# Retention, second routed feed forward, last attention and last feed forward: norms and gates by parts, loops unrolled, the last weights made aside

**Trace summary.** The page is one execution under the profiler, slowest core; times in us unless marked ns, Lnnn a source line. Parts: engine busy times, 40 slices in busy tenths (PEclk is TensorE's granted clock), DMA queues, the critical chain, the costliest instruction groups (busy, mean ns, idle before and its releaser), DMA issues.

```text
span 1552.9 us, 36796 instructions
## 1 busy us (share of the span) xinstructions
PE 1360.0 (88%) x14262; PEld 849.5 (55%) x14354; DVE 1007.0 (65%) x2478; ACT 886.3 (57%) x1460; POOL 788.2 (51%) x729
## 2 busy tenths in 40 slices
PE   5999999997799999999789899869776978999938
PEld 3566666665567777777434344336653654444415
DVE  4777877787844444446488988767755345667653
ACT  4677777764679999999444444322332324555512
POOL 5677787775669999988553343123111004433200
PEclk9999999999899999999799999979986997999968
DMA  8000000000112110001001100000000000000000
GB/s 266 2 9 8 8 9 9 1 16 28 32 32 93 34 38 27 27 27 62 4 31 32 62 32 29 1 27 1 3 3 1 1 7 8 5 9 5 2 0 27
DMA packets 26079, 39.55 MB, mean 25 GB/s; under 512 B 7060, under 2 KB 13112, under 8 KB 25432
## 3 DMA queue, kind: packets, MB, share of 16 engines
q1 hardware_dynamic: 25368, 35.58, 7.1%
q0 software_dynamic: 576, 2.10, 0.7%
HBM read 38.72 MB, written 1.05 MB: 26 GB/s over the span
## 4 chain that ended last, share of the span: by engine, by line
PE 67%; DVE 21%; issue 5%; ACT 4%; POOL 2%; DMA 1%; SPq 0%; POOLq 0%; DVEq 0%; ACTq 0%
PE bank L1835 10%; PE bank L1776 9%; PE bank L821 5%; DVE sbuf L966 4%; PE bank L2317 4%; PE bank L1273 3%; PE bank L759 3%; PE bank L2304 2%; PE bank L775 2%; PE bank L1342 2%; PE bank L2059 2%; PE bank L1323 2%; PE bank L1365 2%; DVE sbuf L333 2%; DVE sbuf L983 2%
## 5 line engine op out<-in xcount | busy, mean ns | idle before, releaser
L1786 ACT ACTIVATE sbuf<-bank,sbuf 128x512 f32<-128x512 f32 (+1 forms) x512 | 322.8, 684 | 28.4 <-PE bank L1776 16.4
L1806 POOL TENSOR_TENSOR sbuf<-sbuf 128x512 f16<-128x512 f32 x256 | 304.6, 1198 | 54.7 <-ACT sbuf L1786 53.6
L1835 PEld LDWEIGHTS bank<-sbuf 128*128 128x128 f16 x3072 | 193.8, 98 | 66.7 <-issue 7.2
L313 POOL TENSOR_TENSOR sbuf<-sbuf 128x2 f32<-128x2 f32 (+2 forms) x31 | 32.1, 1034 | 369.9 <-DVE sbuf L308 369.9
L1835 PE MATMUL bank<-sbuf 128*128 128x128 f16 x3072 | 214.2, 220 | 6.3 <-DVEq L1923 6.3
L1776 PE MATMUL bank<-sbuf 128*128 128x512 f16 x768 | 207.9, 380 | 0.0
L966 DVE TENSOR_REDUCE sbuf<-bank 128x4 f32<-128x1024 f32 x128 | 156.3, 1221 | 74.1 <-PE bank L775 61.8
L1236 POOL TENSOR_TENSOR sbuf<-sbuf 128x512 f16<-128x512 f32 x128 | 148.0, 1177 | 71.4 <-ACT sbuf L1452 71.1
L1918 DVE SCALAR_TENSOR_TENSOR sbuf<-bank,sbuf 128x128 f32<-128x128 f32 x256 | 71.7, 341 | 164.2 <-PE bank L1835 163.9
L717 POOL TENSOR_TENSOR sbuf<-sbuf 128x512 f16<-128x512 f32 x64 | 66.5, 1040 | 157.1 <-ACT sbuf L891 157.1
L821 PE MATMUL bank<-sbuf 128*32 128x256 f32 x2048 | 138.4, 389 | 1.6 <-ACT sbuf L911 1.6
(11 more groups left out here) (292 smaller groups left out, 2704.5 us busy)
## 6 DMA issues: line engine op xcount, KB each, us to landing
sbuf<-w SPq DMA_DIRECT2D x32, 256.0 KB, 2.9
sbuf<-bias_t SPq DMA_DIRECT2D x4, 1024.0 KB, 11.2
sbuf<-ctx_t SPq DMA_DIRECT2D x24, 128.0 KB, 3.2
sbuf<-bias_q POOLq DMA_DIRECT2D x4, 512.0 KB, 11.0
sbuf<-mask_t SPq DMA_DIRECT2D x8, 256.0 KB, 2.7
sbuf<-bias_t SPq DMA_DIRECT2D x8, 256.0 KB, 3.0
sbuf<-mask_q SPq DMA_DIRECT2D x8, 256.0 KB, 3.6
sbuf<-bias_q SPq DMA_DIRECT2D x8, 256.0 KB, 4.1
```

What stands on the lines that cost most here:

```text
L1786: last = act.activation(to, bank[u % 4][:, :], ACT.Gelu, bias=b1[u // U][:, u % FT0:u % FT0 + 1], scale=1 / SCALE)
L1806: g.tensor_tensor(hid16[1][:, u % BUFS, :], hid[:, u % 4, :], hid16[0][:, u % BUFS, :], ALU.subtract)\
L1835: last = pe.matmul(bank[4 + out_no % 2][:, j * P:(j + 1) * P], hid16[h][:, u % BUFS, j * P:(j + 1) * P], w2_16[p][:, w, f * D:(f + 1) * D] ...
```

**Old kernel.**

| what | value |
|---|---|
| median of 3 runs | 1555.14 us (1554.28 to 1558.17) |
| the profiled execution | 1554.71 us, span 1552.9 us |
| PE, DVE, ACT, POOL busy | 1360.0, 1007.0, 886.3, 788.2 us |
| mean granted clock of TensorE | 0.947 of full speed |
| chain that ended last, by engine | PE 67%, DVE 21%, issue 5%, ACT 4%, POOL 2% |

**Task.**

```python
x = x + _L2_xattn_ref(_layernorm(x, axis=-1), ctx_1024, ctx_1024)
x = x + _L2_ffn_ref(_layernorm(x, axis=-1), L2_ffn_gate_w, L2_ffn_w1, L2_ffn_w2, L2_ffn_sfc1, L2_ffn_sfc2, L2_ffn_sfc3)
x = x + _L3_xattn_ref(_layernorm(x, axis=-1), ctx_1024, ctx_1024, mask_Bx1xSxS2_if1, L3_xattn_Wq, ...)
x = x + _L3_ffn_ref(_layernorm(x, axis=-1), L3_ffn_fast_b, L3_ffn_w_fc, L3_ffn_w_proj, L3_ffn_u, L3_ffn_v, L3_ffn_gate)

# L2 attention: a retention, 16 heads of 8, q and k rotated, D a causal decay
scores = jnp.einsum('bhsd,bhtd->bhst', q, k) * D[None]
out = jnp.einsum('bhst,bhtd->bhsd', scores, v)

# L2 feed forward: 16 experts of 64, top 2, and a shared one of 256
shared = einsum(silu(einsum(x, sfc1)) * einsum(x, sfc2), sfc3)
top_w, top_idx = jax.lax.top_k(einsum('bld,ed->ble', x, gate_w), 2)
top_w = jax.nn.softmax(top_w, axis=-1)
h = jax.nn.silu(jnp.einsum('td,ehd->teh', xf, w1))
moe = jnp.einsum('teh,te,edh->td', h, dispatch, w2)

# L3 attention: softmax attention, 16 heads of 8, with projections and biases

# L3 feed forward: ternary weights and a low-rank term
def _bitlinear(x, w):
    scale = clip(mean(abs(w), axis=1), 1e-05, None)
    tern = clip(round(w / scale), -1.0, 1.0)
    return x @ ((w + (tern - w)) * scale).T
h = _bitlinear(x, w_fc) + gate * (x @ v.T @ fast_b.T @ u.T)
r = jnp.maximum(h, 0.0)
return _bitlinear(r * r, w_proj)
```

**Modification.**

`norm` and `gate` are gone. The class `Gate`, which the first routed feed forward used, now serves both, with parts of 8 and 8 tiles for the second. The retention normalises batch `b - 1` for the feed forward after it while it works on batch `b`, computes the first half's gate at its end, and its GpSimd program makes the f16 halves of that feed forward's weights and inputs. That feed forward is unrolled, has its two shared tiles first in each chunk, runs down matmuls two units behind, makes the second half's gate in its first chunk, the norm of the attention after it chunk by chunk, and the weights of the last feed forward in 14 small steps. The attention takes its last norm late, and makes the norm of the last feed forward by batches. The last feed forward is unrolled and runs down matmuls two units behind; the last batch's norm is turned after its seventh unit.

```diff
-        def norm(need_t=True):
-            nm = Norm(need_t, True)
-            at_x = x_steps[0]
-            def vector(v):
-                wait(v, x_done, at_x)
-                nm.stats(v, 0, B)
-                for k in range(CHUNKS):
-                    nm.scale(v, 2 * k, 2 * k + 2)
-            def pool(g):
-                nm.power(g, 0, B)
...
+                self.parts = (None, ((0, 12), (12, TILES)), ((0, 8), (8, TILES)))[layer]
...
+                else:
+                    v.tensor_copy(L, got).then_inc(g_val, 1)
+                    self.read(v, h)
+                    self.maxima(v, h)
+                    c.settle()
+                    v.tensor_tensor(wk[:, T, 0:2], top8[:, T, 0:2], top8[:, T, 0:1].to_broadcast([P, n, 2]), ALU.subtract)\
+                     .then_inc(g_val, 1)
...
-                if late:
-                    pe.wait_ge(nrm_xt, nm.ready(B - 1))
-                if early:
-                    pe.wait_ge(s["evacuated"], QK)
+                pe.wait_ge(nrm_xt, nm.ready(B - 1))
+                pe.wait_ge(s["evacuated"], QK)
...
                 add(CHUNKS - 1)
-                after.scale(v, B - 2, B)
...
+        def gated_feed_forward(nm, after, ahead, tail):
...
+            LAG = 2
+            RING, HIDS = 4, 6
+            gate = Gate(2, nm)
+            tiles = list(range(routed, NT)) + list(range(routed))
+            units = [(c, t) for c in range(CHUNKS) for t in tiles]
...
+            def weights(g):
+                flat = spread[0:E].rearrange("p t c -> p (t c)")
+                g.memset(gates16[0:ROWS], 0.0).then_inc(s["w16"], 1)
...
+                    g.tensor_tensor(flat, flat, scale_col[:, 0:1].to_broadcast([P, n * P]), ALU.mult).then_inc(s["w16"], 1)
+                    g.wait_ge(s["w16"], at + 1)
+                    g.tensor_copy(to[:, 0, :], flat).then_inc(s["w16"], 1)
+                    g.wait_ge(s["w16"], at + 2)
+                    g.tensor_tensor(to[:, 1, :], flat, to[:, 0, :], ALU.subtract).then_inc(s["w16"], 1)
...
+                def inner(m):
+                    c, t = units[m]
+                    if m % NT == 0:
+                        pe.wait_ge(s["x16"], 4 * c + 4)
+                    if m == 0:
+                        pe.wait_ge(s["w16"], WEIGHTS)
+                    if m >= 2:
+                        pe.wait_ge(s["hidden"], m - 1)
+                    if t == 0:
+                        gate.ready(pe, c)
+                    if t >= routed and c >= 2:
+                        gate.ready(pe, 3)
+                        pe.wait_ge(nrm_xt, after.ready(2 * c - 3))
+                    cols = slice(c * CHUNK, (c + 1) * CHUNK)
+                    for k, (w, xk) in enumerate(PASSES):
+                        last = pe.matmul(bank[INNER[m % 2]][:, :], wg16[:, w, t * P:(t + 1) * P], x16[:, xk, cols],
+                                         start=k == 0, stop=k == 2)
+                    if t >= routed:
+                        at = t - routed
+                        for k, (w, xk) in enumerate(PASSES):
+                            last = pe.matmul(bank[UPS[m % 2]][:, :], wu16[:, w, at * P:(at + 1) * P], x16[:, xk, cols],
+                                             start=k == 0, stop=k == 2)
+                    else:
+                        last = pe.matmul(bank[SPREADS[m % 2]][:, :], spread16[0:ROWS, t * P:(t + 1) * P],
+                                         gates16[0:ROWS, cols], start=True, stop=True)
+                    last.then_inc(s["inner"], 1)
...
+                for m in range(len(units) + LAG):
+                    if m == 2:
+                        pe.wait_ge(nrm_xt, nm.ready(B - 2))
+                        for k in range(2):
+                            gate.turn(pe, k, turn_bank(k))
+                    if m < len(units):
+                        inner(m)
+                    if m >= LAG:
+                        down(m - LAG)
+                    if m == at_unit(0, 3):
+                        nm.turn(pe, B - 1, B, bank[EARLY])
+                        gate.logits(pe, 1, bank[EARLY])
+                    if m in (at_unit(0, 0), at_unit(0, 4)):
+                        tail["tensor"](pe, int(m == at_unit(0, 4)), bank[UPS[0]])
+                    if m == at_unit(1, 2):
+                        for k in (2, 3):
+                            gate.turn(pe, k, turn_bank(k))
+                    if m < len(units) and m >= NT and m % NT == TURN_AT:
+                        c = m // NT - 1
+                        if c == 0:
+                            gate.ready(pe, 3)
+                        after.turn(pe, 2 * c, 2 * c + 2, bank[UPS[0]])
+                    if m == at_unit(2, 2):
+                        tail["tensor"](pe, 2, bank[UPS[1]])
+                    if m == at_unit(3, 2):
+                        tail["tensor"](pe, 3, bank[UPS[1]])
...
+                def low(k):
+                    cols = slice(k * CHUNK, (k + 1) * CHUNK)
+                    v.wait_ge(s["gated"], k + 1)
+                    v.tensor_tensor(gates16[LOW, cols], turn_bank(k)[0:E, :], gates16[HIGH, cols], ALU.subtract)\
+                     .then_inc(g_t, 1)
...
+                     .then_inc(x_done, 1)
+                    v.wait_ge(x_done, x0 + k + 1)
+                    after.stats(v, 2 * k, 2 * k + 2)
+                for k in range(2):
+                    low(k)
+                for m in range(len(units)):
+                    hidden(m)
+                    if m == at_unit(0, 4):
+                        gate.scores(v, 1, bank[EARLY])
+                        gate.places(v, 8, 12)
+                    if m == at_unit(0, 5):
+                        gate.places(v, 12, TILES)
+                    if m == at_unit(0, 6):
+                        gate.top(v, 1)
+                    if m == at_unit(0, 7):
+                        gate.choose(v, 1)
+                    if m == at_unit(1, 3):
+                        for k in (2, 3):
+                            low(k)
+                    if m >= NT and m % NT == LAG + 1:
+                        add(m // NT - 1)
+                    if m >= NT and m % NT == LAG + 2:
+                        k = m // NT - 1
+                        after.scale(v, 2 * k, 2 * k + 2)
+                    if m == at_unit(2, 6):
+                        ahead["first"](v)
+                    tail["vector"](v, m, bank[UPS[0]], bank[UPS[1]])
+                add(CHUNKS - 1)
+                after.scale(v, B - 2, B)
...
+        def last_feed_forward(nm, tail):
...
+            def make(pe, step, to):
+                if step == 0:
+                    pe.matmul(to[0:16, :], far["fast_b"][0:16, :], far["u_t"][0:16, :], start=True, stop=True)\
+                      .then_inc(s["made_pe"], 1)
+                if step == 1:
+                    pe.wait_ge(s["made"], 1)
+                    pe.matmul(to[:, :], far["v"][0:16, :], low[0:16, :], start=True, stop=True).then_inc(s["made_pe"], 1)
+                if step == 2:
+                    pe.wait_ge(s["made"], 3)
+                    for t in range(4):
+                        last = pe.transpose(to[:, t * P:(t + 1) * P], fc_e[:, t, :], eye)
+                    last.then_inc(s["made_pe"], 1)
...
+            def ternary(v, n, step):
...
+            def make_vector(v, m, first, second):
+                if m == 3:
+                    v.wait_ge(s["made_pe"], 1)
+                    v.tensor_copy(low[0:16, :], first[0:16, :]).then_inc(s["made"], 1)
+                if m == 7:
+                    v.wait_ge(s["made_pe"], 2)
+                    v.tensor_copy(fast, first[:, :]).then_inc(s["made"], 1)
+                if 16 <= m <= 22:
+                    ternary(v, 0, m - 16)
+                if m == 26:
+                    v.wait_ge(s["made_pe"], 3)
+                    v.scalar_tensor_tensor(fc_t, fast, far["gate"][:, 0:1], second[:, :], ALU.mult, ALU.add)\
+                     .then_inc(s["made"], 1)
+                if m == 27:
+                    v.wait_ge(s["made"], 4)
+                if 27 <= m <= 33:
+                    ternary(v, 1, m - 27)
...
+                def inner(m):
+                    c, t = units[m]
+                    if m == 0:
+                        pe.wait_ge(s["made"], 6)
+                    if t == 0:
+                        pe.wait_ge(nrm_xt, nm.ready(2 * c + 1))
+                    if m >= 2:
+                        pe.wait_ge(s["hidden"], m - 1)
+                    pe.matmul(bank[INNER[m % 2]][:, :], fc_t[:, t * P:(t + 1) * P], xn_t[:, c * CHUNK:(c + 1) * CHUNK],
+                              start=True, stop=True).then_inc(s["inner"], 1)
...
+                    if m == TURN_AT:
+                        pe.wait_ge(nrm_xt, nm.ready(B - 2))
+                        nm.turn(pe, B - 1, B, bank[TURNED])
...
+        def retention(nm, ahead, after, lead):
...
                     wait(pe, s["kept"], b)
+                    if b >= 3:
+                        pe.wait_ge(nrm_xt, after.ready(b - 3))
...
```

(192 more changed lines are left out.)

444 lines of the change are left out of this document (196 added, 248 removed).

**Estimate beforehand.** TensorE was taken to bound the joined stages and to wait between them; 76 us saved less 12 for transposes and 10 for waits gives net 54, so 1501 us, range 1484 to 1522.

**After the run.** Change in run time: -3.2%.

The kernel after the change takes 1503.64 us, median of 4 runs (1501.59 to 1509.26), against 1554.71 us before (4 runs): a ratio of 0.9678, 95% interval 0.9641 to 0.9714. The profiled execution has a span of 1499.6 us against 1552.9 us.

A forecast was written before the change was run, and what follows sets the result against it.

The forecast's parts named there:

- What bounds the stages: Retention and second routed feed forward: TensorE bounds them, busy 10.00 of 10 us mid-stage, VectorE 7.93 and 3.43.
- 27 us saved at the routed feed forward's head: Seam from retention to second routed feed forward: of 35 us only the second half's add, norm and gate, 8 us, stay.
- 12 us saved at the attention: Norm ahead of the last attention, of the same size as one of about 13.2 us: 12 us leave the path.
- 32 us saved at the last feed forward: Of 34.9 us from norm start to first down matmul, 32 saved: weights ready, last norm under six units.
- 3 us from the retention's earlier start: Retention's head: it starts earlier, without its last scaling, which saves 3 us.
- 2 us from the unrolled loops: Feed forwards whose loops the change unrolls: about 2 us saved.
- 12 us given back for transposes in full stages: Transposes of 16 tiles, 4.25 us, move into full stages; three times that, with gate and weight transposes, costs about 12.
- 10 us given back for waits in order inside the units: Inside units: waits for gate, copies into shared banks and GpSimd's weights work ahead of the first power cost 10 us.
- That the last weights would be ready at nearly no cost: Last feed forward: its weights are ready when it starts, assumed within the 32 us saved there.
- The strongest way to the other side: VectorE and GpSimd work delays TensorE in eight retention batches and 50 units: 82 us, about 1573 us; slower had chance 0.03.

**Why the prediction held, and which of its steps missed.**

The main cause of the measured outcome is the one that was forecast: work of VectorE and GpSimd that stood between the stages, with TensorE idle, now runs under TensorE's matmuls. The three seams lost 35.6, 8.6 and 34.8 us, 79.0 together (8.6 is what is left when the longer attention behind its seam is taken off), and the retention and the routed feed forward grew by 29.6 us. With the norm behind the last attention put back alone, the kernel took 1512.8 us instead of 1503.6; with the last weights put back alone, 1512.9. That both are some 9 us (7 to 8 by the ratios to the kernel before, 0.9724 and 0.9728 against 0.9678) and not 13 and 21 is what the second half of the account says: the work is hidden, not free. Only the last seam was put back by runs. For the other two the traces alone stand: between the retention and the routed feed forward, 35.8 us became 0.1.

- What bounds the stages: right. TensorE is busy for 9.3 and 10.0 of 10 us in the middles of the retention and of the routed feed forward, a batch of the retention takes 7.0 us against 6.8 from the third on, and a unit of the feed forward 2.05 us in both kernels. The steady pace is thus no source of the gain.
- 27 us saved at the routed feed forward's head, with a wait of 8 us left for the second half's norm and the gate: right in time. The 35.6 us are gone, and 8.1 us pass between the second unit and the third, for the first half's gate and then the first hidden unit.
- 12 us saved at the attention: measured 8.6 net, after the attention's own new work, the norm for the last feed forward, took back 1.9; so 10.5.
- 32 us saved at the last feed forward: 34.8. The two runs that put back its weights and its norm lengthened this stretch by 21.3 and 12.8 us, 34.1 together.
- 3 us from the retention's earlier start: its first mixing matmul comes 10.3 us behind the stage before, instead of 12.6, so 2.3 us.
- 2 us from the unrolled loops: no run tests it. In the trace before, TensorE waits 0.9 and 1.2 us at the turns of the two loops, and after it doesn't.
- 12 us given back for transposes in full stages: rather too little. Added up over the trace after, TensorE's own time for the new transposes, gate products and weight steps inside the stages is some 17 us. The second and third chunk of the routed feed forward have 1.3 and 0.9 us of it on top of their ten units, which take 20.8 us in both kernels. That these chunks (22.1 and 21.7 us) are still no longer than the mean before (21.9) is because that mean has a half clock at the head and the loop's turn in it.
- 10 us given back for waits in order inside the units: this is the step that failed. It priced each wait by its length and left out what TensorE's clock does behind one. In the routed feed forward, TensorE's waits after the one at the head come to 2.2 us. But its first chunk took 42.0 us instead of 22; 8 of the 20 are the wait at the head, the larger part of the rest is half clock. With matmuls of no use run across the same wait the chunk took 33.0 us and the kernel 1497.0 us; with two small products of the last weights moved from this chunk to the next, 31.2 and 1496.7 us. The products themselves take 2 us at a full clock, so some 9 us of the chunk hung on the clock, and 7 to 9 us of the kernel.
- That the last weights would be ready at nearly no cost, which the 32 us took for granted: wrong, and largely in the same way. Made at their old place again, they lengthened the end by 21.3 us and shortened the routed feed forward by 13.9.

The sum still came out within 3 us (1501 against 1503.6). In the forecast's own terms, with the 8 us wait at the head and the retention's earlier start counted on the side of the savings, some 75 us were saved for a forecast 76 and some 26 given back for 22. That the second came so close is in part luck: too little was set down for the transposes, in the routed feed forward too much for the waits, and half clock, which was not in the sum, made up for it. 3.9 us of the profiled difference were no part of the change but a shorter load at the start.

The strongest way to the other side was that new VectorE and GpSimd work delays what TensorE waits for, by 4 us in each batch of the retention and 1 us in each unit. Units and later batches show nothing of that size, and the retention grew by 5.7 us, not by the 32 that it needed. Single instructions were held up, though: while GpSimd makes the f16 weights, VectorE's sum in the rotation takes 2.42 us, and 0.43 us when it doesn't. The Trainium skill, SBUF — State Buffer, section "Who interferes with whom", says that a VectorE instruction with two inputs in SBUF contends with a GpSimd instruction that reads SBUF, as the ports that the two share are an exclusive lock; the trace agrees, as the sum ends 0.3 us behind GpSimd's 2.44 us multiplication. Spreading GpSimd's instructions over more batches moved the delay to other VectorE instructions and gained nothing (1506.1 us). Nor is it shown that this delay is what lengthened the retention: with GpSimd's weights out of them, its first two batches took 16.8 us against 17.0, and 12.6 before. In both of the longer cases TensorE was at half clock for most of these batches (0.50 to 0.56 from 1085 to 1105 us in the changed kernel; before, 0.50 from 1095 to 1100 us only), which fits the step that failed, but no run had them at a full clock.

**What to carry to other kernels.**

Price a seam from the chain of waits, and then price the stage that will take the work up at its own margin: here over a third of the gross gain went back (29.6 of 79.0 us), most of it in one of four chunks. When a wait of some microseconds remains on TensorE, look at the granted clock behind it before counting only its length; here two small products behind the wait, and what was moved with them, decided whether the half clock ended early, so try what can run elsewhere somewhere else. Here, moving GpSimd work about under VectorE work in SBUF, the on-chip memory that both use, did not remove the contention.

**What the runs showed of the hardware.**

TensorE can be busy for the whole of a stretch and still be granted half its clock: from 1165 to 1170 and from 1180 to 1190 us it was busy for 5.00 of 5 us at 0.50 to 0.52, after an 8 us wait and with f32 products of 16 rows of weights among the matmuls. The same units without these two products, and without the two VectorE copies behind them, ran at 1.00 from 1170 us on. In the kernel with extra matmuls across the wait, the clock was 1.00 through the wait and the first of the products and fell for one short stretch only, 0.70 in 1175 to 1180 us.

VectorE instructions whose operands all lie in SBUF took from 1.12 to 3.97 us for work of 0.28 to 0.60 us while GpSimd streamed 1,024 to 1,280 elements a partition; the mask products, which read PSUM, the memory of TensorE's results, kept their 1.21 us beside it.
